# A four-block graph kernel: sparse stages reordered, dense sweep unrolled, and a residual added by DMA

## The chip, the cores and the metric

The kernel runs on one core of one Trainium2 chip. The metric is the device time of one execution, in microseconds (us). A core has a matrix engine (TensorE, PE), a vector engine (VectorE, DVE), an activation engine (ScalarE, ACT), a general engine (GpSimd, POOL) and a sync engine (SP), each with its own instruction stream; they meet only at semaphores. SP and POOL issue the DMA transfers, which 16 DMA engines carry out.

## The reference

Input `x` is 50,000 nodes by 128 features, float32, with 12,500 edges (`src`, `dst`, `edge_weight`; `dst` is sorted). Four residual blocks follow each other; each starts from a normalised and rectified copy of `x`.

```python
h = relu(layernorm(x)); x = x + attention(h)
# q, k, v at the edges' nodes; softmax over all edges per head; out[src] += v[dst] * attn; @ Wo
h = relu(layernorm(x)); x = x + edge_mlp(h)
# e = mlp([h[src], h[dst]]); agg[dst] += e; returns h + mlp([h, agg])
h = relu(layernorm(x)); x = x + weighted(h)
# softmax of edge_weight per dst; weighted sum of h[src]; scaled to norm 1; + h; mlp; layernorm
h = relu(layernorm(x)); x = x + mean(h)
# mean of h[src] per dst; [h, mean] @ W_out.T + b_out
```

## The kernel before, in words

Only nodes touched by an edge need the sums, so the kernel first works out, for the edges alone, four tables in device memory: `sum_attention` (S0), `sum_edge_mlp` (S1), `sum_weighted` (S2) and `sum_mean` (S3). Then one dense sweep goes once over all 50,000 rows and applies all four blocks.

**Sparse stages.** The edges lie 125 on the partitions by 100 columns, worked in `G` = 25 groups of `U` = 4 columns. The rows of `x` at the edges' ends stay on chip in `RS` (`rows_src`), `RD` (`rows_dst`) and `RV` (`rows_val`). The stages, in order:

- `p0`: POOL gathers x[src] and x[dst]; norms, k/q/v products and scores; beside it a table of each node's largest edge weight is built from one-hot products (`tab`, `table_max`). A slot of each engine handles group a = s, b = s-1 and d = s-2.
- `l0`: messages of equal source in a group are merged by a product with `sel`, multiplied by `Wo`, copied to `y[g % 2]` by ACT (`put_y`) and added to S0 by four indirect DMAs of POOL (`scatter`). The scatter of a group waits for that of the group before it.
- `l1`, `l2`, `l3`: the same with gathers from the table before (`gather1` to `gather3`) for the next block. POOL gathers `lead` groups (4, 6, 7), then alternates: scatter group g, gather group g + lead.

SP meanwhile fills the tables with start values and spreads the keys of each group.

**Dense sweep.** `NG` = 98 groups of 512 rows (128 partitions by 4 rows by 128 features). The engines run `slots`: in slot s each handles several groups at fixed lags: block 1 at lag 0, block 2 at `LB` = 2, block 3 at `LC` = 4, block 4 at `LD` = 5 and `LF` = 6. Slots 0 to 15 are written out, slots 16 to 95 are a hardware loop (`Fori`) of ten turns of `R` = 8 slots, and the rest is written out again. Seven 256 KB transfers go per group: SP loads x, S1, S2, S3 and stores x1 to the output; POOL issues two adding DMAs, S0 added to the loaded x (`d_sum`), and at `PO` = 8 `o` added to the output. DVE's slot begins with x2 = m1 + x1 of group s - 2 and ends with x1 = h1 + x1 of group s, where h1 is what ACT's `norm` (L795) wrote.

Of the kernel before, what the change touches and what calls it, by code (L numbers as in the profile page):

```python
# [34 lines left out]
def build_gnn(nc, x, src, dst, edge_weight, WqT, bq, WkT, bk, WvT, bv, Wd, bd, WoT, bo,  # L35
# [31 lines left out]
    with ctx:  # L67
# [86 lines left out]
        ar_y, ar_far = 0, U * P  # L154
        ar_sc = 2 * U * AW
# [22 lines left out]
        y = [cut(ar_y + k * U * AW, U, AW) for k in range(2)]  # L178
        oh = cut(ar_y, U, P)
# [144 lines left out]
        TURNS = NG // R  # L324
        assert TURNS > 2
        D_COUNTS = dict(s2=8, x1=8, s3=8, h1=2, xn4=2, h2=2, hT1=2, hT2=2, hT4=2, u1=2, u2=2,
                        o=4, s1=4, squares=1)
        rows = [t[:, :, :].rearrange("p c f -> p (c f)")[:, 0:CH * C] for t in (RS, RD, RV)]
        cap = CH * C
        spot = 0  # L330

        def place(name, *shape):
# [5 lines left out]
            if cap < 24 * U * C:  # L338
                t = sb(f"d_{name}", [P, *shape])
                return t[tuple([slice(None)] * (len(shape) + 1))]  # L340
# [15 lines left out]
        dd = phase_sems("d", "var sd rs h1 t1 hT1 hid1 u1 m1 x1h x2 sq norm h2 comb cT cTs hid2 u2 h2p x3 "  # L356
# [3 lines left out]
        d_kept = [sem(f"rows_kept{k}") for k in range(4)]  # L360
        d_in = [sem(f"d_in{k}") for k in range(4)]
# [3 lines left out]
        class Group:  # L365
# [6 lines left out]
            def from_number(self, least):  # L372
                return not isinstance(self.number, int) or self.number >= least
# [5 lines left out]
        def slots(engine, slot, last, first=1):  # L379
# [7 lines left out]
            for s in range(first * R):  # L387
                slot(straight(s), Group(s, s % R, s // 4, s // R))
            with engine.Fori(first, TURNS) as i:
                for j in range(R):  # L390
                    def g(lag, j=j):
                        return Group(i * R + (j - lag), (j - lag) % R, i * (R // 4) + (j - lag) // 4,
                                     i + (j - lag) // R)
                    slot(g, g(0))
            for s in range(TURNS * R, last + 1):
                slot(straight(s), Group(s, s % R, s // 4, s // R))
# [18 lines left out]
        def _(sp):  # L415
# [57 lines left out]
            hold(*l3.due("scat", 64 * G))  # L473

            def base_of(n):
                return bases[n.number] if isinstance(n.number, int) else n.number * ROWS
# [15 lines left out]
            def keep(n):  # L492
# [3 lines left out]
                if isinstance(n.number, int) and n.number == NG - 1:  # L496
# [15 lines left out]
            slots(sp, sp_slot, NG - 1 + SL, 2)  # L512
# [7 lines left out]
        def _(pool):  # L520
# [41 lines left out]
            def scatter(ph, g, table_ap, width):  # L562
# [991 lines left out]
```

## Time and profile before

| | |
|---|---|
| three runs | 2882.31, 2894.64, 2895.46 us, median 2894.64 |
| profiled execution | 2898.14 us, of which the span of the instructions 2896.6 us |
| busy share of the span | PE 77%, DVE 70%, ACT 53%, POOL 49% |
| granted TensorE clock, mean | 0.875 of full speed |
| moved | 379.75 MB, mean 131 GB/s |

The profile's span begins with the first instruction; the time of an execution is 1.5 us longer. Busy shares are means over stages with very different limits, so they are read stage by stage. From the first and last starts of each stage's scatters in the profile, `p0` reaches to about 408 us, `l0` to 699, `l1` to 1172, `l2` to 1509, `l3` to 1858, and the dense sweep takes the rest.

### The profile page before, as it was taken

To read this page: it belongs to the slowest core of one execution; us is meant where nothing else is said; L and a number is where in the kernel's file an instruction comes from. 1 tells how busy PE (TensorE), PEld (TensorE's weight loads), DVE (VectorE), ACT (ScalarE), POOL (GpSimd) and SP (SyncE) were. 2 spreads that over 40 slices of the span, in tenths; PEclk is the share of its full clock that TensorE was granted. 3 is DMA by queue.
4 is the path that set the end of the run, shared out by engine and by line. 5 is a ranking of instruction groups with operands and counts; after the bars stand their busy time and mean duration, and the time that the engine had idled before them with its cause. 6 is when DMAs were issued, how large, how long until landed. Compare 5 with 4: busy or idle time off the path is not lost.

```text
span 2896.6 us, 39787 instructions
## 1 busy us (share of the span) xinstructions
PE 2218.2 (77%) x9950; PEld 1406.5 (49%) x9950; DVE 2019.9 (70%) x8151; ACT 1543.6 (53%) x4384; POOL 1415.2 (49%) x1209
## 2 busy tenths in 40 slices
PE   3888876552777776555537888399999999999997
PEld 2444433221444444454534444166666666666664
DVE  6888864441666664444426766289999999999996
ACT  2655531111444443222214544289898888888995
POOL 6775005666787887777866887411111111111110
PEclk9888878885998888677768989699999999999997
DMA  6565415535899734567332333457777777777772
GB/s 188 178 179 164 125 52 119 118 58 78 150 147 144 119 57 89 143 158 171 52 39 46 54 52 50 100 156 190 190 180 178 179 187 182 185 181 181 179 188 59
DMA packets 410600, 379.75 MB, mean 131 GB/s; under 512 B 34630, under 2 KB 309817, under 8 KB 410425
## 3 DMA queue, kind: packets, MB, share of 16 engines
q1 hardware_dynamic: 305401, 260.74, 32.1%
q0 software_dynamic: 105024, 117.20, 26.6%
q14 instruction: 128, 1.05, 0.1%
q8 instruction: 47, 0.77, 0.1%
HBM read 195.77 MB, written 182.04 MB: 130 GB/s over the span
## 4 chain that ended last, share of the span: by engine, by line
PE 39%; POOL 21%; issue 13%; DVE 12%; DMA 9%; ACT 5%; POOLq 0%; DVEq 0%; SPq 0%; ACTq 0%
PE pb L1001 7%; PE pb L1031 4%; POOL sum_weighted L568 4%; PE pb L1047 4%; PE pb L853 4%; DMA sum_attention<-area,idxO 3%; POOL sum_mean L568 3%; POOL sum_attention L568 3%; POOL rows_val L538 3%; PE pb L842 3%; POOL rows_dst L538 3%; POOL sum_edge_mlp L568 3%; PE pb L1072 3%; PE pb L1074 2%; PE pb L901 2%
## 5 line engine op out<-in xcount | busy, mean ns | idle before, releaser
L795 ACT ACTIVATE rows_dst<-rows_src,rows_val 128x128 f32<-128x128 f32 x1176 | 472.6, 487 | 1.6 <-DVE rows_val L1496 1.6
L616 POOL DMA_DIRECT2D rows_src<-sum_attention x98 | 84.9, 866 | 536.4 <-DMA rows_src<-in_x 517.6
L633 ACT ACTIVATE area<-pb 128x512 f32<-128x512 f32 (+1 forms) x175 | 88.2, 533 | 407.3 <-DMA sum_attention<-area,idxO 215.3
L621 POOL DMA_DIRECT2D out_x<-rows_dst x98 | 85.6, 874 | 326.8 <-DVE rows_dst L1506 313.1
L1425 DVE BATCH_NORM_STATS2 rows_val<-rows_src 128x6 f32<-128x128 f32 x1176 | 236.5, 277 | 11.0 <-DMA rows_src<-sum_attention 10.8
L1031 PE MATMUL pb<-ident,rows_dst 128*128 128x128 f32 x1176 | 183.8, 280 | 67.3 <-ACT rows_dst L795 44.9
L1001 PE MATMUL pb<-w,rows_dst 128*128 128x256 f32 x784 | 223.6, 408 | 0.0
L568 POOL DMA_INDIRECT sum_attention<-area,idxO x100 | 158.7, 1587 | 121.3 <-DMA sum_attention<-area,idxO 77.9
L636 ACT ACTIVATE sd<-mv,eps 128x4 f32<-128x4 f32 (+1 forms) x125 | 37.0, 296 | 305.7 <-DVE mv L1095 305.7
L845 PE MATMUL pb<-bias_parts,ones 3*128 3x512 bf16 x246 | 99.3, 404 | 123.6 <-ACT hTA L630 114.5
L568 POOL DMA_INDIRECT sum_mean<-area,idxO x100 | 160.2, 1602 | 58.4 <-issue 27.7
L568 POOL DMA_INDIRECT sum_edge_mlp<-area,idxO x100 | 162.9, 1629 | 41.9 <-issue 29.2
L568 POOL DMA_INDIRECT sum_weighted<-area,idxO x100 | 159.7, 1597 | 44.5 <-issue 31.8
L1031 PEld LDWEIGHTS pb<-ident,rows_dst 128*128 128x128 f32 x1176 | 137.8, 142 | 87.8 <-ACT rows_dst L795 45.8
L1001 PEld LDWEIGHTS pb<-w,rows_dst 128*128 128x128 f32 x784 | 134.0, 191 | 55.1 <-issue 44.8
L837 PE MATMUL pb<-ident,wA 128*128 128x128 f32 x400 | 73.9, 316 | 112.5 <-ACT wB L643 45.9
L1286 DVE TENSOR_SCALAR sel<-keys_all,keyD 128x512 f32<-128x512 uint16 x300 | 132.4, 503 | 22.4 <-PE pb L987 22.4
L633 ACT ACTIVATE rows_dst<-pb 128x512 f32<-128x512 f32 x221 | 128.9, 583 | 31.1 <-PE pb L853 27.9
L845 PEld LDWEIGHTS pb<-bias_parts,ones 3*128 3x128 bf16 x246 | 22.5, 91 | 233.4 <-ACT hTA L630 120.7
L1506 DVE SCALAR_TENSOR_TENSOR rows_dst<-rows_src,rows_val,pb 128x128 f32<-128x128 f32 x392 | 110.0, 343 | 33.4 <-PE pb L1047 33.4
L1074 PEld LDWEIGHTS pb<-ident,rows_dst 128*128 128x128 f32 x784 | 104.8, 195 | 47.9 <-issue 47.9
L643 ACT ACTIVATE wA<-rows_src,mv 128x128 f32<-128x128 f32 x200 | 82.4, 482 | 77.3 <-DVE mv L1101 77.3
(235 smaller groups left out, 6283.0 us busy)
## 6 DMA issues: line engine op xcount, KB each, us to landing
sum_weighted<-zeros SPq DMA_DIRECT2D x18, 1430.0 KB
rows_src<-sum_weighted SPq DMA_DIRECT2D x98, 260.0 KB, 4.1
sum_attention<-bo_b SPq DMA_DIRECT2D x18, 1408.0 KB
sum_edge_mlp<-zeros SPq DMA_DIRECT2D x18, 1408.0 KB, 7.3
sum_mean<-zeros SPq DMA_DIRECT2D x18, 1408.0 KB, 7.5
rows_src<-in_x SPq DMA_DIRECT2D x98, 256.0 KB, 3.5
rows_dst<-sum_edge_mlp SPq DMA_DIRECT2D x98, 256.0 KB, 3.5
rows_src<-sum_attention POOLq DMA_DIRECT2D x98, 256.0 KB, 4.0
```

What stands on the lines that cost most here:

```text
L538: pool.indirect_dma_start(out=buf[:, u, 0:width], out_offset=None, in_=table_ap, in_offset=at(col_of(idx, g, u))).then_inc(ph[name, g % 4] ...
L568: pool.indirect_dma_start(out=table_ap, out_offset=at(col_of(idxO, g, u)), in_=y[g % 2][:, u, 0:width], in_offset=None, compute_op=ALU.add ...
L633: return act.activation(o, i, ACT.Copy)
L795: ins = act.activation(o[:, u, :], i[:, u, :], func, scale=m[:, 2, t:t + 1], bias=m[:, 3, t:t + 1])
L845: pe.matmul(pb[:, b, :], ones16[0:3, :], parts3[:, at_:at_ + C].unsqueeze(1).broadcast_to([3, U, C]), start=True, stop=False, skip_group_c ...
L853: last = pe.matmul(bank(b)[:, u, :], lhs[:, u, 0:P], rhs, start=bias is None, stop=True, skip_group_check=True)
L1001: last = pe.matmul(pb[:, b + k, 2 * C * u:2 * C * (u + 1)], lhs[:, 2 * k + u, :], w2[:, :], start=False, stop=True, skip_group_check=True)
L1031: last = pe.transpose(bank(b)[:, u, :], tiles[:, u, :], ident[:, :])
L1047: last = pe.matmul(bank(7)[:, u, :], B("hT4", n)[:, u, :], wout[:, 0, :], start=False, stop=True, skip_group_check=True)
L1074: last = pe.matmul(bank(1)[:, u, :], B("s1", n)[:, u, :], ident[:, :], start=False, stop=True, skip_group_check=True)
L1286: ins = ts(sel[:, u, :], kd, col_of(key, g, u), None, ALU.is_equal)
L1425: ins = v.bn_stats(st16[g][:, tile0 + u, :], tiles[:, u, 0:C])
```

## The change

1. The staging buffers `y` go. ACT copies the results of a group to the rows of that group in `RV` or `RD`, and `put_y` has no wait for an earlier scatter.
2. In `p0` norms move one slot earlier (from lag 1 to lag 0), the transposes on PE move ahead of the first `tab`, and the one-hots and `table_max` are spread differently over DVE's slot.
3. In `l1` to `l3` gathers are issued one DMA at a time at an even pace (`gather_one`, `gaps`), after a lead of 4, 9 and 10 groups.
4. The sweep's on-chip buffers lie in the first 20 groups of the edge rows only, and its loads may begin when 20 of the 25 groups of `l3`'s scatter have landed (`LATE` = 5). The load of S3 waits for all 25; so do POOL's slots.
5. The hardware loop of the sweep goes: all slots are written out.
6. x1 = h1 + x1 leaves DVE. POOL issues it as a third adding DMA per group, on-chip rows to on-chip rows, in its slot of lag 2; DVE's x2 waits for its landing.

```diff
@@ buffers of the sweep
+        LATE = 5
+        cap = (CH - U * LATE) * C
+        rows = [t[:, :, :].rearrange("p c f -> p (c f)")[:, 0:cap] for t in (RS, RD, RV)]
@@ slots
-            for s in range(first * R):
-                slot(straight(s), Group(s, s % R, s // 4, s // R))
-            with engine.Fori(first, TURNS) as i:
...
-            for s in range(TURNS * R, last + 1):
+            for s in range(last + 1):
                 slot(straight(s), Group(s, s % R, s // 4, s // R))
@@ SP
-            hold(*l3.due("scat", 64 * G))
+            hold(*l3.due("scat", 64 * (G - LATE)))
...
                 if (n := g(LD - 2)) is not None:
+                    if n.number == 0:
+                        hold(*l3.due("scat", 64 * G))
@@ POOL, sparse stages
-                    pool.indirect_dma_start(out=table_ap, out_offset=at(col_of(idxO, g, u)), in_=y[g % 2][:, u, 0:width],
+                    pool.indirect_dma_start(out=table_ap, out_offset=at(col_of(idxO, g, u)), in_=sums[:, U * g + u, 0:width],
...
+            for ph, zero, one_in, per, target, sums, width, first, gaps in (
+                    (l1, s_zero[1], gather1, 2 * U, S1, RD, C, 4, 21), (l2, s_zero[2], gather2, U, S2, RV, AW, 9, 19),
+                    (l3, s_zero[3], gather3, U, S3, RD, C, 10, 18)):
+                done = 0
+                for g in range(-1, G):
+                    if g >= 0:
...
+                        scatter(ph, g, target, sums, width)
+                    goal = min(per * G, per * first + per * (G - first) * (g + 1) // gaps)
+                    for k in range(done, goal):
+                        one_in(k)
@@ POOL, sweep
+                if (n := g(2)) is not None:
+                    hold(dd["h1"], n.number + 1)
+                    pool.dma_start(B("x1", n), B("h1", n), accum_op=ALU.add).then_inc(d_h1[n.residue % 4], 16)
@@ ACT, p0: the new order of a slot
                 if b is not None:
                     act.wait_ge(*p0.due("oh", b + 1))
                     act.activation(oh16, oh, ACT.Copy, scale=ABSENT).then_inc(p0["oh16s"], 1)
+                copies(0)
+                scaled(b, 1)
+                copies(1)
                 if a is not None:
                     act.wait_ge(*p0.due("var", a + 1))
                     root(sd[:, :], mv[:, 1, :]).then_inc(p0["sd"], 1)
+                scaled(b, 2)
+                if a is not None:
+                    if a > 0:
+                        act.wait_ge(*p0.due("xT", a))
+                    act.wait_ge(*p0.due("rs", a + 1))
+                    norm_relu(wA, rows_at(RS, a), mv, 0)
+                copies(2)
+                scaled(b, 3)
+                copies(3)
+                if b is not None:
                     act.wait_ge(*p0.due("xT", b + 1))
                     cp(hTA[:, :, :], bank(0))
                     cp(hTB[:, :, :], bank(1)).then_inc(p0["hT"], 1)
+                if a is not None:
+                    norm_relu(wB, rows_at(RD, a), mv, U).then_inc(p0["xn"], 1)
+                scaled(a, 0)
@@ ACT, put_y
-                if g >= 2:
-                    act.wait_ge(*ph.due("scat", 64 * (g - 1)))
-                cp(y[g % 2][:, :, 0:C], bank(b)).then_inc(ph["ysb"], 1)
+                cp(rows_at(sums, g), bank(b)).then_inc(ph["ysb"], 1)
@@ PE, p0
                 kvq(0)
                 kvq(1)
+                if b is not None:
+                    pe.wait_ge(*p0.due("xn", b + 1))
+                    transposes(0, wA)
+                    transposes(1, wB, p0["xT"])
                 tab(0)
                 kvq(2)
                 tab(1)
                 kvq(3)
-                if b is not None:
-                    pe.wait_ge(*p0.due("xn", b + 1))
-                    transposes(0, wA)
-                    transposes(1, wB, p0["xT"])
                 tab(2)
                 tab(3)
@@ DVE, p0 (the slot begins with this; table_max(3) of a group moves to the next slot)
                 if b is not None:
-                    v.wait_ge(*p0.due("sd", b + 1))
-                    scales(ca, mv, sd, 2 * U).then_inc(p0["rs"], 1)
+                    if b > 0:
+                        v.wait_ge(*p0.due("tab", U * b))
@@ DVE, sweep
                 if (n := g(LB)) is not None:
                     v.wait_ge(dd["m1"], n.number + 1)
-                    v.wait_ge(dd["x1h"], n.number + 1)
+                    v.wait_ge(d_h1[n.residue % 4], nth(n))
                     tt(B("x1", n), bank(2), B("x1", n), ALU.add).then_inc(dd["x2"], 1)
...
-                if (n := g(0)) is not None:
-                    v.wait_ge(dd["h1"], n.number + 1)
-                    tt(B("x1", n), B("h1", n), B("x1", n), ALU.add).then_inc(dd["x1h"], 1)
```

## Rows read from the trace of the kernel before

**Rows 1.** Busy us (and instructions) by stage, then granted clock, DMA share, GB/s.

```profile
core 0: us, PE busy (x) PEld busy (x) DVE busy (x) ACT busy (x) POOL busy (x), PEclk, DMA share, GB/s
41.00:392.00 351.00, 309.01 (x1046) 165.83 (x1046) 290.57 (x1075) 203.74 (x570) 173.27 (x178) 0.82 0.53 158
432.00:699.00 267.00, 139.51 (x398) 71.96 (x396) 107.36 (x348) 27.55 (x49) 158.71 (x101) 0.81 0.55 97
699.00:1172.00 473.00, 337.81 (x1407) 203.00 (x1407) 281.66 (x1017) 186.78 (x402) 368.61 (x300) 0.87 0.68 111
1172.00:1509.00 337.00, 183.09 (x1125) 166.56 (x1125) 145.53 (x476) 80.97 (x201) 259.42 (x200) 0.75 0.56 118
1509.00:1858.00 349.00, 248.81 (x800) 133.63 (x800) 214.50 (x928) 144.63 (x475) 257.93 (x200) 0.85 0.32 47
1926.00:2003.00 77.00, 77.00 (x415) 51.82 (x414) 74.53 (x335) 71.38 (x216) 13.46 (x16) 1.00 0.76 192
2003.00:2798.00 795.00, 776.47 (x4110) 520.73 (x4109) 741.80 (x3319) 711.35 (x2134) 137.36 (x158) 0.99 0.73 183
```

**Rows 2.** One line of `p0`, once per group: count, durations, first and last start.

```profile
L665 ACT ACTIVATE area<-area x25: 612/613/615, 41.1 to 391.7; 128x512 bf16<-128x512 f32 x25
```

**Rows 3.** Waits of 41 to 392 us: who for whom, total us, times, longest.

```profile
DVE area L1202 <- PE pb L901: 48.7, 51, 1.9
PE pb L899 <- ACT area L665: 40.2, 23, 2.6
```

**Rows 4.** POOL's timeline in `l0`: start, us, and in brackets the idle time before.

```profile
509.54 1.66 POOL L568 DMA_INDIRECT sum_attention<-area,idxO  x1 [2.52 <-DMA sum_attention<-area,idxO]
511.50 1.58 POOL L568 DMA_INDIRECT sum_attention<-area,idxO  x1 [0.30 <-issue]
...
520.68 1.55 POOL L568 DMA_INDIRECT sum_attention<-area,idxO  x1 [3.71 <-DMA sum_attention<-area,idxO]
```

**Rows 5.** POOL's waits in `l0` and in `l3`: total us, times, longest.

```profile
POOL sum_attention L568 <- DMA sum_attention<-area,idxO: 77.9, 23, 8.3
...
POOL sum_mean L568 <- ACT area L633: 15.3, 3, 14.7
```

**Rows 6.** Timeline where the dense sweep begins.

```profile
1857.68 0.33 SPq L484 DMA_DIRECT2D rows_src<-in_x  x1
...
1860.87 0.96 POOL L616 DMA_DIRECT2D rows_src<-sum_attention  x1 [4.95 <-DMA rows_src<-in_x]
...
1868.78 0.87 DVE L1425 BATCH_NORM_STATS2 rows_val<-rows_src 128x6 f32<-128x128 f32 x4 [10.82 <-DMA rows_src<-sum_attention]
```

**Rows 7.** The chain of waits in written-out slots: one line per slot, first and last.

```profile
1942.11 1.09 PE pb L1047 x8
...
1990.45 1.09 PE pb L1047 x8
```

**Rows 8.** POOL's add of S0: durations, its register moves in the loop, its landing.

```profile
L616 POOL DMA_DIRECT2D rows_src<-sum_attention x98: 857/863/962, 1860.9 to 2814.9; - x98
...
L616 POOLq MOVE rows_src<-sum_attention x80: 29/29/29, 1998.7 to 2793.9; - x80
...
DMA to landing us min/median/max: 3.7/4.0/7.8
```

**Rows 9.** Timeline of one slot: h1 on ACT, its add on DVE, the next slot's start.

```profile
2274.38 1.64 ACT L795 ACTIVATE rows_dst<-rows_src,rows_val 128x128 f32<-128x128 f32 x4
...
2276.60 0.68 DVE L1518 TENSOR_TENSOR rows_src<-rows_dst,rows_src 128x512 f32<-128x512 f32 x1
...
2277.20 0.68 DVE L1448 TENSOR_TENSOR rows_src<-pb,rows_src 128x512 f32<-128x512 f32 x1
```

**Rows 10.** DMA queues of 2000 to 2400 us: packets, MB, share of 16 engines.

```profile
q1 hardware_dynamic: 28483, 52.02, 38.4%
q0 software_dynamic: 11520, 20.98, 34.5%
```

**Rows 11.** The queue of POOL's transfers in 430 to 600 us, inside `l0`.

```profile
q0 software_dynamic: 9072, 4.13, 24.7%
```

More of the change, by code:

```diff
@@ L176, in cut @@
             return t if len(shape) == 1 else t.rearrange("p (a b) -> p a b", b=shape[1])
-        y = [cut(ar_y + k * U * AW, U, AW) for k in range(2)]
-        oh = cut(ar_y, U, P)
+        oh = cut(ar_oh, U, P)
         far_row = cut(ar_far, TF, dt=bf16)[0:1, :]
@@ L360, in build_gnn @@
         d_kept = [sem(f"rows_kept{k}") for k in range(4)]
+        d_h1 = [sem(f"hidden_sum{k}") for k in range(4)]
         d_in = [sem(f"d_in{k}") for k in range(4)]
@@ L372, in from_number, with slots @@
             def from_number(self, least):
-                return not isinstance(self.number, int) or self.number >= least
+                return self.number >= least
         def B(name, n):
             return bufs[name][n.residue % D_COUNTS[name]]
-        def slots(engine, slot, last, first=1):
+        def slots(slot, last):
             def straight(s):
@@ L573, in _ @@
                 hold(*l0.due("oidx", g + 1))
-                scatter(l0, g, S0, C)
+                scatter(l0, g, S0, RV, C)
             hold(*l0.due("scat", 64 * G))
-            def gather1(g):
-                if g >= 2:
-                    gathered(l1, "gs", g - 2)
-                    gathered(l1, "gd", g - 2)
-                if g >= 3:
-                    hold(*l1.due("took", g - 2))
-                gather(l1, "gs", g, rows_at(RV, g), C, S0, srcI)
-                gather(l1, "gd", g, gB[g % 3], C, S0, dstI)
@@ new lines, in gather1, with gather2, gather3 @@
+            def gather1(k):
+                g, u = k // (2 * U), k % (2 * U)
+                if u < U:
+                    gather_one(l1, "gs", g, u, rows_at(RV, g), C, S0, srcI)
+                else:
+                    if u == U and g >= 3:
+                        hold(*l1.due("took", g - 2))
+                    gather_one(l1, "gd", g, u - U, gB[g % 3], C, S0, dstI)
+            def gather2(k):
+                gather_one(l2, "gs", k // U, k % U, rows_at(RD, k // U), C, S1, srcI)
+            def gather3(k):
+                gather_one(l3, "gs", k // U, k % U, rows_at(RV, k // U, AW), AW, S2, srcI)
@@ L624, in _ @@
             PO = LF + 2
[L625 removed]
+            slots(pool_slot, NG - 1 + PO)
         @block.scalar
@@ L648, in act_p0, with scaled @@
                 a, b, d = at(0), at(1), at(2)
[L650 to L652 removed]
+                def scaled(g, u):
+                    if g is not None:
+                        act.wait_ge(*p0.due("f1", U * g + u + 1))
+                        act.activation(ohv[:, u % 2, :], f1[:, u % 2, :], ACT.Copy, scale=ml[:, g % 2, u:u + 1])                            .then_inc(p0["ohvs"], 1)
                 def copies(u):
+                    if d is None:
+                        return
                     act.wait_ge(*p0.due("kvq", U * d + u + 1))
@@ L1027, in _ @@
             in_slots(pe_l3, 3)
+            pe.wait_ge(*l3.due("x3", G))
+            pe.wait_ge(*l3.due("ysb", G))
             def tr(b, tiles):
@@ L1216, in dve_p0 @@
                 product(0)
-                table_max(0)
-                one_hot(2)
+                table_max(b, 0)
+                one_hot(b, 2)
+                if a is not None:
+                    v.wait_ge(*p0.due("sd", a + 1))
+                    scales(ca, mv, sd, 2 * U).then_inc(p0["rs"], 1)
                 product(1)
```

125 lines of the change are left out of this document (41 added, 84 removed).

## The prediction

> **What bounds the kernel now.** I first cut the span into stages and read each engine's busy share in each [rows 1]. No engine bounds all of them.
>
> In `p0` DVE is busy 290.6 of 351 us and PE 309.0. A group takes (391.7 - 41.1)/24 = 14.61 us [rows 2]. The waits [rows 3] show the two engines stopping for each other: DVE idles 48.7/24 = 2.0 us per group until PE's `tab` products end, and PE 40.2/24 = 1.7 us until ACT has made `oh16`. Neither stop is work.
>
> In `l0` POOL is busy 159 of 267 us, and most of the rest is the wait for the scatter before to land: 77.9 us [rows 5]. Four issues of 1.55 us, three gaps of 0.30 and a landing wait of 2.52 are 9.6 us per group; the group shown took 520.68 - 509.54 = 11.1 [rows 4]. In `l1`, `l2`, `l3` POOL is busy 369 of 473, 259 of 337 and 258 of 349 us [rows 1], and every issue has its 0.30 us behind it besides: these stages run at the pace of POOL's queue. ACT makes POOL wait in one place that matters, 14.7 us once in `l3` [rows 5]: the first scatter, after the lead of gathers.
>
> In the dense sweep PE is busy 77.0 of 77 us in the written-out slots and 776.5 of 795 in the loop, at clocks of 1.00 and 0.99 [rows 1]. The chain of waits there is nothing but PE: six starts of L1047 from 1942.11 to 1990.45, so 48.34/5 = 9.67 us per slot [rows 7]. In the loop a slot takes (2793.9 - 1998.7)/79 = 10.07 us [rows 8]. The same work is 0.40 us dearer per slot, 3.2 us per turn. DVE is 93% busy there, DMA 73%.
>
> **The change, part by part.** The sum is made against the profiled execution's own 2898.1 us, which is 3.5 us above the median of the runs.
>
> *p0.* The same instructions in another order. ACT writes `oh16` first in its slot instead of behind the norms, and the norms no longer stand between DVE's `scales` and PE's first `tab`. If only PE's wait for ACT goes, a group takes 14.61 - 1.7 = 12.9 us; if only DVE's wait for PE goes, 14.61 - 2.0 = 12.6. DVE's own work is 290.6/351 x 14.61 = 12.1 us, the floor. The added waits are DVE's for all `tab` of the group before, at the head of its slot with everything of DVE behind it, and ACT's for `xT`. PE's last two `tab` come while DVE still has a one-hot, a product and a reduction to do, so I put the first at nothing, and what it would cost uncovered is one `tab` per group, the 2.0 us of now. I take 13.0 us: 24 x 1.6 = **-39 us**. Bounds: 12.4 us (-53) and 14.0 us (-15), where most of the stop has only moved.
>
> *l0, without `y`.* The scatter waits for the scatter before it, so the freed copy of ACT shortens nothing directly; DVE and PE now run ahead, and the fills that SP paces by DVE spread differently. At 9.6 us for each of 25 groups the stage would take 241 instead of some 266 us; the excess of 25 us is landings slowed by fills, which stay as many. I take **-6 us**, bounds 0 and -18.
>
> *l1, l2.* `l1` keeps lead 4 and 168 gathers over 21 gaps are 8 per gap, exactly as now: 0. In `l2` 12 more gathers come first and fewer in each gap; POOL's total is the same, so 0.
>
> *l3.* Twelve more gathers stand before the first scatter. POOL does work it must do anyway during the 14.7 us for which it now waits for ACT: **-15 us**, bounds -12 and -16.
>
> *Entry to the sweep.* The last scatter lands at about 1857.68, x is loaded, POOL issues the add of S0 at 1860.87, and it lands among twelve other loads at 1868.78, 7.8 us later [rows 6, 8]. With x, S1 and S2 of four groups loaded ahead, POOL issues at once and the add takes the usual 4.0 us [rows 8]: -7 us. Against it stand twelve transfers beside the last five scatters; one delayed landing costs 1.2 us (3.71 - 2.52 [rows 4]). SP's new hold on S3 has behind it only loads that wait for a later add anyway. **-6 us**, bounds -1 and -8.
>
> *The sweep written out.* 80 slots go from 10.07 to 9.67: **-32 us**, bounds 0 and -35.
>
> *The third adding DMA.* DVE loses 0.68 us per slot [rows 9]. PE sets the slot, so that is worth 0 once the loop is gone; it lowers DVE from 9.4 to 8.7 of 9.67 us. The new chain: h1 is ready at 2274.38 + 1.64 = 2276.02; POOL needs 0.86 us to issue, and landing comes 4.0 us after the start of the issue, at the worst seen 7.8 [rows 8, 9]. x2 of that group starts two slots later, at 2277.20 + 9.67 = 2286.87. It lands at about 2280.5, 6 us early, and at the worst at 2284. Behind the waiting add on POOL's queue stand the output's add, ready at nearly the same time, and the next group's S0 add, due a slot later. POOL's three issues take 2.6 us of a slot. So the latency is covered; if it were not, each microsecond past 6 would cost 98 us in all.
>
> Its price at the DMA engines is not in the trace, since no transfer there adds on-chip rows to on-chip rows. 400 us are 39.7 slots. The five plain transfers of a slot take 0.384 x 400/39.7/5 = 0.77 us of all 16 engines each, the two adding ones 0.345 x 400/39.7/2 = 1.74 [rows 10]. One of these two reads device memory and writes on chip, the other the reverse, and their mean is the nearest row: 1.74. Below: 0.77, a plain transfer; nothing at all is excluded, as bytes move. Above: the scatters, which add in 512-byte pieces: 0.247 x 170 us/16 groups = 2.6 us per 256 KB [rows 11]. Now the engines are busy 0.73 x 10.07 = 7.35 us per slot; after, 9.1 of 9.67, 94%. With 2.6 it is 9.95, and the slot becomes at least that: 80 x 0.28 + 18 x 0.28 = 27 us of the 32 are lost.
>
> The Trainium skill, "DMA: Bandwidth & Descriptors", section "Specifications", gives the fabric a ceiling of 435 GB/s. By it eight transfers of 256 KB in 9.67 us, some 217 GB/s, would leave half free, and the sum would stay -32 for this part with no risk; by the row the engines' time, not the bytes, is nearly used up, and I go by the row.
>
> Sum: -39 - 6 - 15 - 6 - 32 = **-98 us**, 2800 in the profiled execution's terms and 2797 as a median.
>
> **The rivals.**
> 1. *DMA becomes the bound of the sweep.* For it: 94% planned occupancy, and 73% in bursts already. Against: deep buffers, and 6 us of slack. At 9.95 to 10.1 us per slot the sweep gains 0 to 5 us: about 2828.
> 2. *p0 keeps its stop.* The order only moves it, or PE's clock (0.82 now) falls with new gaps. 14.0 us per group: 2821.
> 3. *Both:* about 2852.
> 4. *Slower: the on-chip add costs far more than the other adds.* The place is the DMA engines in the sweep. The other parts give 66 us, so the kernel is slower once a slot exceeds about 10.07 + 66/98 = 10.7 us, which needs an add of 10.7 - 7.35 = 3.4 us, twice the nearest row and above the farthest. At 4.0 us the slot is 11.35: 80 x 1.28 + 18 x 1.68 = +133, less 66: about 2962. For it: source and destination share the chip's memory. Against: both kinds of add average the same price with one side on chip.
> 5. *POOL's queue bounds the sweep.* Three issues plus two waits in order. It needs issues of about 3 us; the 98 seen took 857 to 962 ns [rows 8], with DVE 93% busy. It would give a slot of about 10.2: 2849. The Trainium skill, "SBUF — State Buffer", warns that a GpSimd-issued DMA of 620 ns can take about 3100 ns beside a vector operation that uses both ports; three of these would be 9.3 us of 9.67. No such issue shows in this sweep.
> 6. *The change does not do what it says:* the loop's 0.40 us is not the turn but something that stays. Against it: the same slot written out takes 9.67 us. Then 2829.
>
> **How the numbers follow.** Forecast 0.60; rival 1, 0.11; rival 2, 0.14; rival 3, 0.03; rival 4, 0.04; rival 5, 0.02; rival 6, 0.02; a better `p0` and `l0` than I take (both at their bounds: 53 - 39 + 18 - 6 = 26 us more, 2771), 0.04. The likeliest case gives 2797. The range runs from 2768 to 2840; above it lie rivals 3, 4 and 5 and little else. Half a per cent, 14 us, is about what a measurement of this kernel can tell from no change. Every case but rival 4 is faster by far, 0.96 together; of that I take 0.04 for what I have not seen, half to no change and half to slower: faster 0.92, same 0.02, slower 0.06.
>
> **What would show it.** `p0`: starts of the `oh16` activation 13.0 us apart and DVE's wait for PE's `tab` under 0.5 us per group. `l3`: no wait of POOL for ACT over a few microseconds. Entry: the first S0 add issued within 1 us of the last landing, the first statistics of DVE about 4 us later. Sweep: L1047's successor every 9.67 us from slot 8 on, PE never waiting for DVE at every eighth slot, the software queue's share at about 54% of the engines (three adds of 1.74 us in 9.67), DVE not waiting for the landing of the h1 add. The prediction is wrong if DVE waits for that landing in steady slots, if loads arrive late, or if `p0`'s spacing stays above 14 us.

## The result, and the profile after

The changed kernel takes 2792.87 us (median of four runs, 2789.07 to 2794.49) against 2895.05 us for the kernel before (four runs, 2882.31 to 2902.16). The ratio is 0.965, with a 95% interval from 0.961 to 0.969. The forecast was 2797. The profiled execution took 2794.31 us, its span 2792.6 us; before they were 2898.14 and 2896.6.

So close a sum hides terms that missed. The table cuts both spans at the first scatter of `l0`, the first gather of each later stage, and the first S0 add of the sweep; its last line is the rest of the span.

| part | before | after | measured | forecast |
|---|---|---|---|---|
| up to the first scatter of `l0` | 432.6 | 379.2 | -53.4 | -39 |
| `l0` | 266.4 | 270.8 | +4.4 | -6 |
| `l1` | 473.7 | 475.8 | +2.1 | 0 |
| `l2` | 336.8 | 341.4 | +4.6 | 0 |
| `l3`, up to the first S0 add | 351.4 | 338.4 | -13.0 | -15 |
| from the first S0 add to the end | 1035.7 | 987.0 | -48.7 | -38 |
| sum | 2896.6 | 2792.6 | -104.0 | -98 |

The forecast's -6 for the entry stands in the last part, with the -32 of the sweep; of what was measured for the entry, 2.5 us fall into the line of `l3` (POOL's wait before the first S0 add went from 4.95 to 2.47 us) and 3.6 into the last line.

How far a stage moves by itself shows in the profiles of the experiments below whose edit does not touch it: `l0` reads 270.2 to 272.8 us, `l1` 472.5 to 476.9, `l2` 341.1 to 342.3, `l3` 337.8 to 343.9. So the +2.1 of `l1` is no finding, while the changes of the other stages lie outside this spread, as far as the one profile of the kernel before can tell.

The windows of the changed kernel, to be held against [rows 1] (the first is `p0`, the second `l0`, the last a stretch of the sweep; the columns are those of [rows 1]):

```profile
37.00:345.00 308.00, 261.57 (x1072) 142.06 (x1072) 295.26 (x1101) 211.80 (x586) 172.41 (x181) 1.00 0.62 182
379.00:650.00 271.00, 117.95 (x398) 58.20 (x396) 109.09 (x348) 29.98 (x49) 159.83 (x101) 0.75 0.56 95
...
1943.00:2700.00 757.00, 757.00 (x4118) 515.18 (x4117) 709.81 (x3248) 712.14 (x2139) 207.78 (x237) 1.00 0.92 221
```

In `p0` DVE is now busy 295.3 of 308 us, 96%, and PE's granted clock rose from a mean of 0.82 to 1.00, which is the higher of its two levels (2.4 GHz) all of the time. In the sweep PE is busy in every microsecond. POOL is busy 207.8 of 757 us where the loop had it at 137.4 of 795, and the DMA share went from 0.73 to 0.92.

The same activation as in [rows 2], and DVE's two longest waits in `p0`, against [rows 3]:

```profile
L668 ACT ACTIVATE area<-area x25: 629/630/631, 42.2 to 339.7; 128x512 bf16<-128x512 f32 x25
```
```profile
DVE area L1203 <- PE pb L899: 2.3, 3, 1.3
DVE mv L1101 <- ACT sd L638: 1.7, 1, 1.7
```

(339.7 - 42.2)/24 = 12.40 us per group, and 48.7 us of DVE waiting for `tab` have become 2.3.

POOL's largest wait in `l0`, against the 77.9 us of [rows 5]:

```profile
POOL sum_attention L561 <- DMA sum_attention<-rows_val,idxO: 82.3, 23, 11.0
```

DVE's line in `l0` that waited longest before the change, first after it, then before it (count, busy us and mean ns, then the idle time ahead and who ended it). Since ACT no longer holds it back, DVE runs ahead of the scatters, its wait for PE falling from 108.6 to 16.9 us:

```profile
L1290 DVE TENSOR_SCALAR sel<-keys_all,keyS 128x512 f32<-128x512 uint16 x92 | 41.4, 512 | 16.9 <-PE pb L858 16.9
```
```profile
L1286 DVE TENSOR_SCALAR sel<-keys_all,keyS 128x512 f32<-128x512 uint16 x92 | 39.2, 488 | 108.6 <-PE pb L860 108.6
```

The entry to the sweep, against [rows 6]:

```profile
1801.61 1.54 POOL L561 DMA_INDIRECT sum_mean<-rows_dst,idxO  x1 [0.30 <-issue]
1805.01 0.32 SPq L500 DMA_DIRECT2D rows_src<-sum_mean  x1
1805.62 2.79 POOL L615 DMA_DIRECT2D rows_src<-sum_attention  x3 [2.47 <-DMA sum_mean<-rows_dst,idxO]
1809.95 0.33 SPq L475 DMA_DIRECT2D rows_src<-in_x  x1
1809.97 0.87 DVE L1429 BATCH_NORM_STATS2 rows_val<-rows_src 128x6 f32<-128x128 f32 x4 [45.25 <-DMA rows_src<-sum_attention]
```

POOL issues three adds of S0 at once. DVE's first statistics start 1809.97 - 1803.15 = 6.8 us after the last scatter's issue ended; before it was 1868.78 - (1854.38 + 1.54) = 12.9.

The chain in the sweep, against [rows 7], and the landings of the new add, against [rows 8]:

```profile
2300.28 1.09 PE pb L1048 x8
...
2386.30 1.09 PE pb L1048 x8
```
```profile
L619 POOL DMA_DIRECT2D rows_src<-rows_dst x98: 858/860/1222, 1814.8 to 2733.6; - x98
...
DMA to landing us min/median/max: 3.3/5.6/8.1
```

Nine slots between the two starts: 86.02/9 = 9.56 us, below the 9.67 that I took for PE's own pace. The h1 add lands 5.6 us after its issue in the median, 8.1 at the latest; DVE never waits for it between 1943 and 2700 us. The software queue's share over 2000 to 2400 us is 53.5%, where 54% was forecast from 1.74 us per add; over a slot of 9.56 us that is a mean of 1.71 us for each of the three adds.

### The profile page after: what moved, and what is told of

Read it like the earlier page. It is cut to its first block, busy times and chain, and to the rows that moved or that the text cites. A ratio compares the mean times of both kernels' runs of the same rounds, so it can differ in the third digit from the quotient of the medians.

```text
span 2792.6 us, 37682 instructions
## 1 busy us (share of the span) xinstructions
PE 2109.6 (76%) x9950; PEld 1350.5 (48%) x9950; DVE 1974.8 (71%) x8053; ACT 1547.1 (55%) x4384; POOL 1498.4 (54%) x1307
## 4 chain that ended last, share of the span: by engine, by line
PE 40%; POOL 28%; issue 15%; DMA 10%; DVE 6%; ACT 2%; POOLq 0%; DVEq 0%; ACTq 0%
PE pb L999 8%; PE pb L851 5%; PE pb L1032 5%; POOL sum_weighted L561 4%; POOL sum_mean L561 4%; POOL rows_val L573 4%; POOL sum_edge_mlp L561 4%; PE pb L1048 4%; PE pb L858 3%; PE pb L840 3%; PE pb L1073 3%; PE pb L1075 3%; POOL area L573 3%; PE pb L995 2%; POOL sum_attention L561 2%
## 5 line engine op out<-in xcount | busy, mean ns | idle before, releaser
L561 POOL DMA_INDIRECT sum_attention<-rows_val,idxO x100 | 159.8, 1598 | 124.5 <-DMA sum_attention<-rows_val,idxO 82.3
L939 PE MATMUL pb<-area 128*128 128x396 bf16 x300 | 64.9, 340 | 181.7 <-DVE pb L1320 173.6
L561 POOL DMA_INDIRECT sum_edge_mlp<-rows_dst,idxO x100 | 162.3, 1623 | 45.0 <-issue 29.2
L561 POOL DMA_INDIRECT sum_weighted<-rows_val,idxO x100 | 159.6, 1596 | 49.8 <-issue 26.8
L561 POOL DMA_INDIRECT sum_mean<-rows_dst,idxO x100 | 159.2, 1592 | 46.9 <-issue 28.3
L1032 PEld LDWEIGHTS pb<-ident,rows_dst 128*128 128x128 f32 x1176 | 138.6, 142 | 59.0 <-issue 41.6
L619 POOL DMA_DIRECT2D rows_src<-rows_dst x98 | 88.3, 901 | 95.1 <-ACT rows_dst L793 82.0
L623 POOL DMA_DIRECT2D out_x<-rows_val x98 | 110.3, 1125 | 46.3 <-DVE rows_val L1510 39.3
L635 ACT ACTIVATE hTA<-pb 128x512 f32<-128x512 f32 x100 | 59.9, 599 | 125.3 <-PE pb L858 90.9
L1075 PEld LDWEIGHTS pb<-ident,rows_val 128*128 128x128 f32 x784 | 103.8, 193 | 47.4 <-issue 47.4
L843 PE MATMUL pb<-bias_parts,ones 3*128 3x512 bf16 x246 | 98.5, 400 | 33.2 <-ACT hTA L632 24.1
```

The lines of the kernel that those rows point to most:

```text
L561: pool.indirect_dma_start(out=table_ap, out_offset=at(col_of(idxO, g, u)), in_=sums[:, U * g + u, 0:width], in_offset=None, compute_op=ALU ...
L635: return act.activation(o, i, ACT.Copy)
L1032: last = pe.transpose(bank(b)[:, u, :], tiles[:, u, :], ident[:, :])
L1075: last = pe.matmul(bank(1)[:, u, :], B("s1", n)[:, u, :], ident[:, :], start=False, stop=True, skip_group_check=True)
```

## The experiments

Each starts from the changed kernel, so a longer time is what the undone part was worth. Where no rounds are named, the time is that of a single run. Stage times are cut as in the table above.

**1. The old order of `p0` (p0_order_back).**

The functions `act_p0`, `pe_p0` and `dve_p0` are again those of the kernel before.

> The changed kernel with the old order of the first sparse stage on ACT, PE and DVE; all else as changed. Theory: the order alone took that stage from 14.61 to 12.40 us per group (24 x 2.21 = 53 us), so it returns to about 14.6 and the run takes about 2845 us. Rival: it came from something else in the change (buffers, other loads); then the spacing of the oh16 activation stays near 12.4 us and the run near 2793.

Measured: 2842.04 us.

```profile
L667 ACT ACTIVATE area<-area x25: 612/613/615, 40.7 to 382.6; 128x512 bf16<-128x512 f32 x25
...
DVE area L1203 <- PE pb L899: 40.2, 41, 1.9
```

A group takes (382.6 - 40.7)/24 = 14.25 us, and DVE's wait for `tab` is back. The order is worth 49 us, and this is the largest part of the gain. The 0.36 us per group by which it stays under the 14.61 of [rows 2] goes with a granted clock of 0.85 in place of 0.82 (PE is busy 298.1 of 342 us, 12.4 us per group, where [rows 1] have 12.9); what raised the clock is not shown.

**2. More work for DVE in `p0` (dve_more).**

```diff
                     c(tt(apart, kd_u, over_cols(cols(keyD, a)), ALU.not_equal))
+                    c(tt(apart, kd_u, over_cols(cols(keyD, a)), ALU.not_equal))
```

> Edit: in p0 one operation of DVE that does not touch PE or ACT, the comparison of the spread keys with the own keys (0.71 us), is done twice per group. Theory: since the new order, p0 runs at DVE's own pace, 12.40 us per group with DVE busy 295 of 308 us, so the 0.70 us come on top in full: 13.1 us per group, and 25 x 0.7 = 17 us more: 2810. Rival: the order of the waits between the three engines sets the 12.40 us, and DVE's 4% idle time plus its slack hides the extra work: at most 12.6 us per group, 2793 to 2798.

Measured: 2829.2 us, and (364.8 - 43.3)/24 = 13.40 us per group:

```profile
L668 ACT ACTIVATE area<-area x25: 629/630/631, 43.3 to 364.8; 128x512 bf16<-128x512 f32 x25
```
```profile
DVE area L1203 <- PE pb L899: 7.2, 9, 1.0
```

The theory held in kind: nothing of the 0.70 us is hidden. It was even too mild: 1.00 us came on top, of which DVE's longer wait for `tab` explains (7.2 - 2.3)/24 = 0.2; 0.1 is left open. The part before `l0` grew by 25 us. Of the other 10 us, 5.5 lie in `l3`, where POOL waited 6.6 us for ACT; why work in `p0` should reach there stays open.

**3. PE's transposes back at their place (transposes_late).**

```diff
                 kvq(1)
-                if b is not None:
-                    pe.wait_ge(*p0.due("xn", b + 1))
-                    transposes(0, wA)
-                    transposes(1, wB, p0["xT"])
                 tab(0)
                 kvq(2)
                 tab(1)
                 kvq(3)
+                if b is not None:
+                    pe.wait_ge(*p0.due("xn", b + 1))
+                    transposes(0, wA)
+                    transposes(1, wB, p0["xT"])
```

> Edit: in p0 the eight transposes of PE go back to where they were, behind kvq(3) and between tab(1) and tab(2); the new order of ACT and of DVE stays. Theory: the gain of p0 is that ACT and DVE were reordered, so that the one-hots come first and the norms in the middle; with DVE the bound, PE's order matters only as far as it delays a tab or a copy, and a group stays within 0.3 us of 12.40: 2793 to 2800. Rival: the place of the transposes was what mattered, since ACT now waits for them before the norms and between its copies; then tab(2) and tab(3) come 1.2 us later, DVE waits for them again, and a group takes 13.3 to 14.3 us: 2815 to 2840.

Measured: 2901.88 us, and (442.2 - 42.2)/24 = 16.67 us per group. Theory and rival both fell: this one misplaced step costs 109 us, more than the whole change gives. The waits of ACT and DVE in `p0` (who for whom, total us, times, longest) say why:

```profile
ACT wA L645 <- PE pb L835: 106.1, 24, 6.3
DVE sel L1195 <- ACT sel L635: 85.1, 23, 4.9
```

and so does one slot:

```profile
244.14 0.58 DVE L1190 TENSOR_SCALAR area<-area,keyf 128x396 bf16<-128x396 f32 x1
...
245.06 0.60 PE L835 MATMUL pb<-ident,wB 128*128 128x128 f32 x4
...
245.70 1.65 ACT L645 ACTIVATE wA<-rows_src,mv 128x128 f32<-128x128 f32 x4 [3.22 <-PE pb L835]
...
247.41 0.27 ACT L635 ACTIVATE sel<-pb 128x144 f32<-128x144 f32 x1
...
247.71 0.31 DVE L1195 TENSOR_TENSOR sel<-pb,sel 128x144 f32<-128x144 f32 x1 [3.00 <-ACT sel L635]
```

ACT's new wait for `xT` stands in the middle of its slot, ahead of its norms. Behind it on ACT's queue is the copy of `q` that DVE's product needs. With the transposes late, ACT waits 106.1/24 = 4.4 us per group and DVE 85.1/24 = 3.5 for the copy behind that wait. ACT's new order needs PE's new order: without it `p0` is 2 us per group slower than it was before the change.

**4. The hardware loop back (loop_back).**

```diff
-            for s in range(last + 1):
+            for s in range(first * R):
+                slot(straight(s), Group(s, s % R, s // 4, s // R))
+            with engine.Fori(first, TURNS) as i:
...
+            for s in range(TURNS * R, last + 1):
                 slot(straight(s), Group(s, s % R, s // 4, s // R))
```

> The changed kernel with the hardware loop of the dense sweep restored, ten turns of 8 slots, the add of h1 still by DMA. Theory: the turn stops DVE for about 2 us and PE waits for DVE behind it, so a slot in the loop goes from 9.56 to about 9.9 us, 80 x 0.35 = 28 us, about 2821. Rival: with DVE relieved of one operation per slot the turn is absorbed, and less than 8 us are lost.

Measured in three rounds: 2819.68 us (2812.19 to 2822.81), ratio 0.972, from 0.970 to 0.975. The sweep grew by 21.3 us, not 32. The register moves that the output's add carries in the loop give the slot:

```profile
L632 POOLq MOVE out_x<-rows_val x80: 29/29/29, 1946.6 to 2717.0; - x80
```

(2717.0 - 1946.6)/79 = 9.75 us, 0.19 above the written-out slot. In the kernel before the same subtraction gave 10.07 - 9.67 = 0.40. A turn costs less where DVE has 0.68 us less to do. The 0.19 makes 15 of the 21 us; the rest is not placed.

**5. The add of h1 back on DVE (h1_on_dve).**

```diff
-                if (n := g(2)) is not None:
-                    hold(dd["h1"], n.number + 1)
-                    pool.dma_start(B("x1", n), B("h1", n), accum_op=ALU.add).then_inc(d_h1[n.residue % 4], 16)
...
-                    v.wait_ge(d_h1[n.residue % 4], nth(n))
+                    v.wait_ge(dd["x1h"], n.number + 1)
...
+                if (n := g(0)) is not None:
+                    v.wait_ge(dd["h1"], n.number + 1)
+                    tt(B("x1", n), B("h1", n), B("x1", n), ALU.add).then_inc(dd["x1h"], 1)
```

> The changed kernel with x1 = h1 + x1 back on DVE, slots still written out. Theory: the slot goes back from 9.56 to the 9.67 us of the written-out slots before, since PE waits a little for DVE's comb each slot: 98 x 0.11 = 11 us, about 2804; the DMA share of the sweep falls from 0.92 to 0.76. Rival A: the add's place is worth nothing, 2793. Rival B: the DMA engines, 92% busy, cost more than DVE gains, and this kernel is faster than 2790.

Measured in three rounds: 2806.55 us (2803.07 to 2808.0), ratio 0.968, from 0.966 to 0.970. The slot is 9.67 us again: nine of them in the chain, (1991.01 - 1904.01)/9.

```profile
1904.01 1.09 PE pb L1045 x8
...
1991.01 1.09 PE pb L1045 x8
```

The output's adds of the kernel before, of this one and of the changed one:

```profile
L621 POOL DMA_DIRECT2D out_x<-rows_dst x98: 863/873/899, 1925.6 to 2888.7; - x98
```
```profile
L620 POOL DMA_DIRECT2D out_x<-rows_val x98: 863/873/899, 1868.2 to 2798.1; - x98
```
```profile
L623 POOL DMA_DIRECT2D out_x<-rows_val x98: 863/1115/1489, 1864.3 to 2784.7; - x98
```

From the first to the last this is 963.1, 929.9 and 920.4 us. The first two both have the add on DVE and differ by the loop: 33.2 us, for which 32 were forecast. The sweep as a whole, from its first S0 add, goes from 998.9 to 987.0 us by the third adding DMA. That DMA, to which the forecast gave nothing, is thus worth 12 us; under the loop it is worth 963.1 - 940.2 = 23 us between the first and the last add to the output (kernel before against loop_back). The loop and the add overlap: together they give some 44 us, whichever goes first.

Where PE loses the 0.1 us is seen in one slot. First the kernel of this experiment, then the changed one:

```profile
1959.87 1.12 DVE L1471 SCALAR_TENSOR_TENSOR rows_dst<-rows_src,rows_val,rows_dst 128x128 f32<-128x128 f32 x4
...
1960.11 1.05 PE L1072 MATMUL pb<-ident,rows_val 128*128 128x128 f32 x8
...
1961.04 0.42 PEld L1029 LDWEIGHTS pb<-ident,rows_dst 128*128 128x128 f32 x4
1961.04 0.66 PE L1029 MATMUL pb<-ident,rows_dst 128*128 128x128 f32 x4
```
```profile
2317.22 1.12 DVE L1474 SCALAR_TENSOR_TENSOR rows_dst<-rows_src,rows_val,rows_dst 128x128 f32<-128x128 f32 x4
...
2317.59 1.05 PE L1075 MATMUL pb<-ident,rows_val 128*128 128x128 f32 x8
...
2318.39 0.45 PEld L1032 LDWEIGHTS pb<-ident,rows_dst 128*128 128x128 f32 x4
2318.48 0.60 PE L1032 MATMUL pb<-ident,rows_dst 128*128 128x128 f32 x4
```

PE's transposes of the mixed h2 wait for DVE's product that makes it (the semaphore `comb`). With the add on DVE that product ends at 1960.99, when 0.17 us of PE's work before are left; without it, it ends at 2318.34, 0.30 us before PE's work does, so more of the weight load runs under that work.

All slots between 1943 and 2700 us bear this out. In both kernels the load starts 0.05 us after the product's end in every slot, so DVE releases it in both; PE's work before has 0.18 us left in the median with the add on DVE, and 0.28 without. A slot of PE has fourteen runs of matmuls. From start to start, eleven of them take the same time in both kernels, to a nanosecond; the run that ends in the weight load takes 0.040 us longer with the add on DVE, the transposes behind the load 0.055 and the run before 0.013, together the 0.108 us. The view of waits called PE never idle in either kernel: a tenth of a microsecond per slot hid in the overlap of load and product.

**6. A second new add per group (second_add).** It adds a buffer that is idle in the sweep to a scratch buffer.

```diff
                     pool.dma_start(B("x1", n), B("h1", n), accum_op=ALU.add).then_inc(d_h1[n.residue % 4], 16)
+                    if n.number > 1:
+                        hold(s_spare[n.number % 2], 16 * (n.number // 2))
+                    pool.dma_start(B("spare", n), wA[:, :, :], accum_op=ALU.add).then_inc(s_spare[n.number % 2], 16)
```

> The changed kernel with one more adding DMA per group in the sweep, on-chip rows (constant ones, not used by the result) added to spare on-chip rows. Theory: engine time is the limit, 0.92 x 9.56 = 8.8 us busy per slot plus 1.75 makes 10.55, so the slot becomes 10.6 us or a little more and the run about 2893. Rival: half of the fabric is free, the slot stays at 9.6 us and the run near 2795.

**7. Three new adds per group beside that of h1 (four_adds).** The new add of experiment 6 three times over, each with scratch buffers of its own.

> The changed kernel with three more adding DMAs per group in the sweep (constant on-chip rows added to spare on-chip rows, not used by the result), after one more cost nothing per slot while the share of the DMA engines rose from 0.92 to 1.06. Theory: the share is a sum over packets that overlap, not an occupancy, and the engines saturate only later; six adds and five plain transfers at 1.74 and 0.77 us would read 14.3 us of 9.56, so if they cannot overlap that far the slot is now over 11 us and the run over 2930. Rival: a slot still near 9.6 us, the run under 2830; then the engines' real limit lies beyond six adds.

Measured: 2806.15 and 2970.43 us. Windows of the sweep with one more add and with three:

```profile
1943.00:2700.00 757.00, 757.00 (x4120) 515.43 (x4119) 709.10 (x3247) 712.37 (x2140) 278.75 (x317) 1.00 1.06 249
```
```profile
1943.00:2700.00 757.00, 682.26 (x3421) 453.67 (x3422) 584.64 (x2704) 595.32 (x1779) 348.02 (x395) 0.94 1.10 253
```

With one more add the slot stays at 9.56 us and PE stays busy all of the time, though the DMA share reads 1.06: the theory of 10.6 us fell. The sweep as a whole grew by 5.6 us, most of it before the first output add; a further 6 us lie in the stages before, which the edit does not touch. With three more the slot is (1093.6/97) 11.3 us from the first to the last output add, PE is busy 682 of 757 us, and DVE waits for the very landing that had always been early:

```profile
DVE rows_src L1458 <- DMA rows_src<-rows_dst: 120.0, 60, 3.8
```

So the theory that the occupancy of 94% bounds the sweep fell: the changed kernel, at 221 GB/s and 0.92, had room for one add more and not for three. With three more, the traffic went no higher than 253 GB/s and a share of 1.10. POOL's adds of S0 then landed 13.7 us after their issue in the median, against 4.5 with one more, and SP's loads of x 7.0 against 6.1; whether the engines or POOL's queue filled first is not shown. A share above one also shows that it sums the times of packets that overlap, so it can't be read as the filled part of a slot. The Trainium skill, "DMA: Bandwidth & Descriptors", section "Specifications", gives the fabric 435 GB/s. The room at 221 GB/s agrees with it; the 253 GB/s beyond which this sweep did not get lie far below it, and here the measurement decides.

**8. The wait for an earlier scatter back in `put_y` (y_wait_back).**

```diff
                 act.wait_ge(*ph.due("y", g + 1))
+                if g >= 2:
+                    act.wait_ge(*ph.due("scat", 64 * (g - 1)))
```

> The changed kernel with ACT's wait in put_y restored (the copy of group g waits for the scatter of group g - 2), results still copied to their own rows. Theory: without that wait DVE and PE run ahead in the stage l0 and SP's fills come earlier, which made l0 4 us longer (270.8 against 266.4), so l0 returns to about 266 us and l1 and l3 stay. Rival: the lengthening has another cause and l0 stays at 271 to 272 us.

Measured: 2786.02 us; `l0` takes 265.8 us, against 270.8. POOL's wait for landings:

```profile
POOL sum_attention L561 <- DMA sum_attention<-rows_val,idxO: 78.6, 23, 9.0
```

The sign of the forecast's `l0` was wrong: the freed copy costs 5 us, of which the wait for landings shows 82.3 - 78.6 = 3.7. The time of the whole run lies too near that of the changed kernel to tell a single run apart.

**9. The fills moved into `p0` (fills_in_p0).**

```diff
-                else:
-                    fill(1, g - FILLS)
+                for r in range(FILLS * g // G, FILLS * (g + 1) // G):
+                    fill(1, r)
...
-                if g % 2 == 0 and early + g // 2 < FILLS:
-                    fill(1, early + g // 2)
```

> The changed kernel with all 18 fills of the second table issued during p0 and none in l0. Theory: the landings of scatters in l0 are late only where a fill runs beside them; 9 of the 11 fills in that time go, and l0 falls from 271 to about 250 us, p0 stays at 12.4 us per group, the run takes about 2773 us. Rival A: landings are late for another reason, l0 stays. Rival B: p0's gathers slow down by as much.

Measured in three rounds: 2787.3 us (2780.88 to 2802.24), ratio 0.964, from 0.960 to 0.968. `p0` stays at 12.40 us per group, and `l0` takes 265.0 us. Taking the fills of S1 out of `l0` gives 6 us of the 25 that I had put down to fills; the rest of the late landings has another reason, which stays open. The freed copy is still in this kernel, so beside fewer fills it costs less: 2.3 us, by the 262.7 of experiment 12, which has the wait back.

**10. No prefetch beside the last scatters (late_back).**

```diff
-            hold(*l3.due("scat", 64 * (G - LATE)))
+            hold(*l3.due("scat", 64 * G))
```

> The changed kernel with SP's loads for the sweep again held until all 25 groups of the last scatter have landed. Theory: the first S0 add is issued about 3.2 us after the last landing instead of 0.6 and takes near 8 us instead of 4.2, so the first statistics of DVE come 6 us later, and the run takes 2799 us. Rival: the loads ahead slow the last scatters by as much, and the run stays within 2 us of 2793.

Measured: 2794.0 us, no difference. The entry of this kernel:

```profile
1798.36 1.54 POOL L561 DMA_INDIRECT sum_mean<-rows_dst,idxO  x1 [0.30 <-issue]
...
1804.95 0.96 POOL L615 DMA_DIRECT2D rows_src<-sum_attention  x1 [5.05 <-DMA rows_src<-in_x]
...
1812.51 0.88 DVE L1429 BATCH_NORM_STATS2 rows_val<-rows_src 128x6 f32<-128x128 f32 x4 [46.69 <-DMA rows_src<-sum_attention]
```

DVE starts 1812.51 - 1799.90 = 12.6 us after the last scatter's issue, 5.8 more than in the changed kernel. But the last scatter is issued some 4 us earlier within `l3` (331.8 us after its first gather, against 335.9; in the other kernels with the prefetch and the lead of 10 it is 335.2 to 341.4). No load runs beside the scatters here. The gain of the prefetch was mostly taken back by the landings that it delayed.

**11. The leads of gathers back (leads_back).**

```diff
-                    (l1, s_zero[1], gather1, 2 * U, S1, RD, C, 4, 21), (l2, s_zero[2], gather2, U, S2, RV, AW, 9, 19),
-                    (l3, s_zero[3], gather3, U, S3, RD, C, 10, 18)):
+                    (l1, s_zero[1], gather1, 2 * U, S1, RD, C, 4, 21), (l2, s_zero[2], gather2, U, S2, RV, AW, 6, 19),
+                    (l3, s_zero[3], gather3, U, S3, RD, C, 7, 18)):
```

> Edit: in the two later tables the lead of gathers goes back from 9 and 10 groups to 6 and 7, so each gap again holds 4 gathers (76 over 19, 72 over 18) in place of 3.4 and 3.3; the gathers are still issued one at a time. Theory: the longer lead of l2 costs what it leaves out of the gaps (POOL waited 22.9 us for landings there against 12.8 before), and only the lead of l3 pays. Then l2 falls from 341.4 to about 337, and l3 rises from 338.4 by the 15 us of POOL's wait for ACT to about 352: 2792.9 - 4.5 + 14 = about 2802. Rival: l2 is longer for another reason (the shared rows, or gathers one at a time), so it stays at 341, and l3 at 352 gives 2807. A second rival: the wait for ACT does not come back either, since put_y no longer waits, and the time stays at 2789 to 2793.

Measured: 2808.21 us; `l2` 337.9 and `l3` 352.2 us. POOL waits for ACT again in `l3`:

```profile
POOL sum_weighted L561 <- DMA sum_weighted<-rows_val,idxO: 20.5, 11, 2.9
...
POOL sum_mean L561 <- ACT rows_dst L635: 14.9, 4, 12.8
```

The stages came as the theory had them: the longer lead of `l3` is worth 13.8 us, that of `l2` costs 3.5. The reason for the latter is not shown, since POOL's waits for landings in `l2` barely fell (22.9 to 20.5 us).

**12. Three repairs together (both_l0).** The edits of experiments 8 and 9, and the lead of `l2` alone at 6.

> Edit: three repairs on the changed kernel together: put_y waits for the scatter two groups before again, the filling of the second table is spread evenly over p0 instead of half of it falling into l0, and the lead of l2 is 6 groups with 4 gathers per gap (that of l3 stays 10). Each of the first two alone gave an l0 of 265 us in place of 271. Theory: they cure the same thing (transfers colliding with the scatters of l0), so together l0 is 260 to 265, and l2 at 337 gives 4 us: 2792.9 - 6 - 4 - (0 to 5) = 2778 to 2783. Rival: they add up in full, l0 at 259, 2776. Rival: the repairs are within what one profile differs from the next, and the time stays at 2787 to 2793.

Measured in five rounds: 2787.28 us (2783.13 to 2790.64), ratio 0.962, from 0.960 to 0.964. The profiled execution has `l0` at 262.7 and `l2` at 339.3 us. This is 5.6 us below the changed kernel and above the 2778 to 2783 of the theory, and the intervals of the two ratios overlap: the stages show the repairs, the total hardly does, and they don't add up.

## Why the prediction was right, and where it was not

The direction and the total came out, the total in part by luck, as errors of some 10 us offset each other. Every part that I gave a gain to gained, save `l0` and, net of its cost, the entry. Step by step:

- *`p0`, -39:* right in mechanism, mis-sized. A group takes 12.40 us, not 13.0. I took only part of the two stops away; both went, and what remains is DVE at 96%. The floor that I had worked out from DVE, 12.1 us, was the better guide, and dve_more shows that DVE sets the pace. That floor left out PE, whose own work before was 309.0/351 x 14.61 = 12.9 us per group, above what was reached. PE got faster as well: as its granted clock went from 0.82 to 1.00, its work fell to 261.6/308 x 12.40 = 10.5 us. Work times clock is 10.5 or 10.6 us in four kernels (12.9 x 0.82 before, 12.4 x 0.85 in p0_order_back, 11.6 x 0.91 in dve_more, 10.5 x 1.00). At the old clock PE's work alone would have been longer than the 12.40 reached. The prediction had the clock as a risk and not as a gain. PE's transposes ahead of the first `tab`, to which I gave no term of their own, are what the rest depends on: transposes_late.
- *`l0`, -6:* wrong in sign, +4.4. The sentence that failed is that the freed copy "shortens nothing directly", and so at worst gives nothing. Engines that run ahead also move the transfers that they pace; y_wait_back puts the price at 5 us. That it comes by the fills beside the scatters is likely, since taking those out gives 6 us as well and both repairs together only 8, but no trace shows the single collision.
- *`l1` and `l2`, 0:* `l1` came out within what it moves by itself, `l2` is off by 4.6. For `l2` I reasoned from POOL's unchanged total of work; with fewer gathers per gap it is longer all the same, and leads_back gives 3.5 us back.
- *`l3`, -15:* leads_back has 13.8, within the bounds. The -13.0 of the table is this, with 4 us lost to the prefetch and 2.5 won by the earlier first S0 add.
- *Entry, -6:* the step that I described happened in full, 12.9 us becoming 6.8. What it costs beside the scatters I put at one landing, 1.2 us, and it is some 4; late_back finds no net gain.
- *Loop, -32:* right as it was put, with the add still on DVE: 33.2 us, kernel before against h1_on_dve. It holds only in this order. With the lighter DVE the loop costs 0.19 us per slot, and putting it back into the changed kernel lengthens the sweep by 21 us, not 32.
- *Third adding DMA, 0:* wrong, and the whole miss of the last line of the table: 33.2 for the loop, 11.9 for this and 3.6 for the entry are its 48.7. The failed sentence is "PE sets the slot, so that is worth 0". PE's busy time was full, but the slot still hung on DVE, 9.67 us with the add on it and 9.56 without: a weight load that can't start early is no idle time in any view. As the load follows DVE's product in the changed kernel too, 9.56 us is not shown to be PE's own pace either. Of the price at the queue, 1.74 us, the total was right (53.5% for 54%). The new add's own share is lower: h1_on_dve with its two adds has 37.8% of 9.67 us, the changed kernel 53.5% of 9.56, and the difference is 1.46 us.
- *Rival 1, by occupancy:* the reading behind it was wrong. An occupancy of 94% from summed packet times is not nearness to a limit. Second_add went to 1.06 without lengthening a slot. The ceiling of 435 GB/s that the Trainium skill, "DMA: Bandwidth & Descriptors", section "Specifications", gives was nearer here than my row: at 221 GB/s there was room.
- *Rival 5:* POOL's issues did grow, without mattering. The output's add takes 1115 ns in the median, up to 1489, where with two adding DMAs per group (h1_on_dve) it takes 873. The longest issue of POOL in the changed sweep took 1610 ns. The 3100 ns of which the Trainium skill, "SBUF — State Buffer", section "A bandwidth-pool intuition that's wrong (but worth ruling out)", warns beside a vector operation that holds the shared port show nowhere.

The errors offset each other: -14 in `p0` and -11 in the sweep, against +10 in `l0` and +9 in the three stages behind it; -6 in all.

## What to carry to other kernels

When two engines stop for each other, the own work of the one that does not change its speed is the estimate of what reordering reaches (here DVE's 12.1 us, where 12.40 came out); PE's busy time at a lowered clock, 12.9 us, was no floor. Then look for the one wait whose queue holds the other engine's next input: moved by one step, it costs more than the reordering gives. An engine that is busy all of the time may still be paced by another, if its weight loads start late; test it by taking work off the neighbour. What two changes in the same stretch are worth depends on which goes first, so name the order when you price them. And before a transfer or a copy is set free, ask what it will now collide with, for two such freedoms here (`y` in `l0`, the loads beside the last scatters) gave back what they had won, or more.

## What the hardware showed unexpectedly

- The DMA share of the profile passes 1: 1.06 at 249 GB/s with a slot no longer than before, 1.10 at 253 GB/s as the most that this mix of 256 KB transfers reached in any run here. With three more adds the extra one landed 15.9 us after its issue in the median, where the h1 add in the changed kernel took 5.6.
- PE's granted clock in `p0` rose from 0.82 to 1.00 when its stops went, and was 0.79 where they grew (transposes_late, 37 to 440 us). The two went together. In `l0` it fell from 0.81 to 0.75, and that is not what `l0` lost: fills_in_p0 takes 265.0 us there at 0.76, y_wait_back 265.8 at 0.80. POOL sets the time there.
- An adding DMA from on-chip rows to on-chip rows took no more of the engines than those with one side in device memory. The mean of three adds is 53.5% x 400 us in 41.8 slots, 1.71 us each; the new one by itself, as the difference to h1_on_dve, takes 1.46, where the two others take 37.8% x 9.67/2 = 1.83.
